# Another order of work in the slots of a four-layer sequence kernel: experts, PDE step, attention, rotation

## What was changed

Only offsets and the cutting of pieces change; every operation is there before and after. The attention of group 0 begins at slot 50 instead of 48, and the other back parts move with it. Group 3 is prepared from slot 5 instead of 8, group 4 from 14 instead of 12, group 7 from 45 instead of 46. The first wave of experts runs in slots 10 to 23 (before 8 to 23), the second in 24 to 40 (23 to 40). The first two waves' scatters move from slots 7 and 10 to 5 and 11. The two gathers of a group go from offsets -4 and -3 to -5 and -2. The combination is cut in two halves at -1 and 0, and the PDE's five pieces become seven. GpSimd's grid products go from offset 1 to 6, behind the scatters of the third wave for group 0. The second normalization's statistics go from 46 to 45, its root from 46 to 49, its transposition from 48 to 49, its low half from 49 to 52. The output product goes from 45 to 44, the feed-forward's second product from 56 to 55, the rotation from 58 to 59. The diff, cut to its core:

```diff
-ATTEND, LEAD = 48, 18
-PRE_AT = (0, 1, 3, 8, 12, 16, 42, 46)
+ATTEND = 50
+LEAD = 18
+PRE_AT = (0, 1, 3, 5, 14, 16, 42, 45)
 ...
-PRE_LATER = dict(... router=8, top=9, gap=10, gates=10, rank=12, place=13)
+PRE_LATER = dict(... router=8, top=8, gap=11, gates=10, rank=12, place=13)
-MOE_FROM, MOE_TO = (8, 23, 40, 71), (23, 40, 71, 116)
-SCATTER_AT = (7, 10, 30, 60)
+MOE_FROM = (10, 24, 40, 71)
+MOE_TO = (23, 40, 71, 116)
+GATHER = (-5, -2)
+COMBINE = (-1, 0)
+SOURCES = 1
+SHIFTED = 2
+EDGES = 3
+CROSS = 3
+MIXED = 4
+UPDATE = 5
+CLIPPED = 5
+POOL_PRODUCTS = 6
+PDE_AT = 4
+STATS_AT = (6, 45)
+ROOT_AT = (6, 49)
+APPLY_AT = (7, 47)
+LN_AT = (9, 49)
+SPLIT_AT = (10, 52)
+QK_AT = (11, 13)
+V_AT = 16
+SPREAD_AT = (14, 15)
+K_HEADS_AT = (17, 17, 22, 25)
+Q_HEADS_AT = (20, 24, 28, 31)
+TURN_CX = 43
+BIAS_AT = 44
+OUT_AT = 44
+SO_FAR_AT = 47
+F1_OFF = 54
+F2_AT = 55
+ROTATE_AT = 59
+STORE_AT = 60
+SCATTER_AT = (5, 11, 30, 60)
 ...
-        QK_AT, V_AT, PDE_AT, LN_AT, TURN_CX, OUT_AT, F2_AT = (11, 13), 15, 4, (9, 48), 44, 45, 56
 ...
# SyncE: spread 13, 15 -> 14, 15; heads of K 16, 17, 22, 26 and of Q 20, 24, 28, 32 -> as above
# GpSimd
-                    n = of_back(s, k - 4)
+                    n = of_back(s, GATHER[k])
                     if n is not None:
                         gather(n, k, dst)
-                n = of_back(s, 1)
+                n = of_back(s, POOL_PRODUCTS)
                 if n is not None:
                     pde_products(n)
 ...
-                n = of_back(s, 46)
+                n = of_back(s, ROOT_AT[1])
                 if n is not None:
                     norm_root(n, 1)
 ...
# VectorE
                 for which in range(2):
-                    n = of_back(s, LN_AT[which] + 1)
+                    n = of_back(s, SPLIT_AT[which])
                     if n is not None:
                         norm_split(n, which)
-                    n = of_back(s, (6, 46)[which])
+                n = of_back(s, STATS_AT[1])
+                if n is not None:
+                    norm_stats(n, 1)
+                for half in range(2):
+                    n = of_back(s, COMBINE[half])
                     if n is not None:
-                        norm_stats(n, which)
-                for piece in range(5, 0, -1):
-                    n = of_back(s, piece)
+                        combine(n, half)
+                for off, piece_of in ((SOURCES, pde_sources), (SHIFTED, pde_shifted), (EDGES, pde_edges), (CROSS, pde_cross),
+                                      (MIXED, pde_mixed), (UPDATE, pde_update), (CLIPPED, pde_clipped)):
+                    n = of_back(s, off)
                     if n is not None:
-                        pde(n, piece)
-                n = of_back(s, 0)
-                if n is not None:
-                    combine(n)
+                        piece_of(n)
+                n = of_back(s, STATS_AT[0])
+                if n is not None:
+                    norm_stats(n, 0)
```

More of the change, by code:

```diff
@@ L49 @@
 GMAX = max(b - a for a, b in WAVES)
-ATTEND, LEAD = 48, 18
-PRE_AT = (0, 1, 3, 8, 12, 16, 42, 46)
+ATTEND = 50
+LEAD = 18
+PRE_AT = (0, 1, 3, 5, 14, 16, 42, 45)
 PRE_SOON = dict(stats=0, norm=0, turn=1, istats=1, coef=2, apply=2, router=3, top=3, gap=4, gates=4, rank=5, place=6)
-PRE_LATER = dict(stats=0, norm=1, turn=3, istats=4, coef=5, apply=6, router=8, top=9, gap=10, gates=10, rank=12, place=13)
+PRE_LATER = dict(stats=0, norm=1, turn=3, istats=4, coef=5, apply=6, router=8, top=8, gap=11, gates=10, rank=12, place=13)
 SOON = 3
-MOE_FROM, MOE_TO = (8, 23, 40, 71), (23, 40, 71, 116)
+MOE_FROM = (10, 24, 40, 71)
+MOE_TO = (23, 40, 71, 116)
 RUNS = (0, 1)
-SCATTER_AT = (7, 10, 30, 60)
+GATHER = (-5, -2)
[28 more added lines that the diff above has]
+SCATTER_AT = (5, 11, 30, 60)
 CLEAR_AT = (0, 2, 8, 20)
@@ L99 @@
 BLOCKS_IN = [[i for i in range(NB) if block_slot(i) == s] for s in range(SLOTS)]
-F1_OFF = 54
 def of_pre(s, piece):
@@ L579, in _ @@
                         block_load(i)
-                for at, which in ((13, 0), (15, 1)):
-                    n = of_back(s, at)
+                for which in range(2):
+                    n = of_back(s, SPREAD_AT[which])
                     if n is not None:
                         to_spread(n, which)
-                n = of_back(s, 15)
+                n = of_back(s, min(K_HEADS_AT[0], Q_HEADS_AT[0]))
                 if n == 0:
                     sp.wait_ge(blocks_zero, 4)
-                for at, j in ((16, 0), (17, 1), (22, 2), (26, 3)):
+                for j, at in enumerate(K_HEADS_AT):
                     n = of_back(s, at)
@@ L591, in _ @@
                         head_rows(n, j, 0)
-                for at, j in ((20, 0), (24, 1), (28, 2), (32, 3)):
+                for j, at in enumerate(Q_HEADS_AT):
                     n = of_back(s, at)
@@ L601, in _ @@
                     load(f2[:], a["L2_cond_W2"].rearrange("(t p) d -> p t d", p=P), f2_in)
-                n = of_back(s, -4)
+                n = of_back(s, GATHER[0])
                 if n is not None:
                     load_xb(n)
-                n = of_back(s, 60)
+                n = of_back(s, STORE_AT)
                 if n is not None:
@@ L798, in _ @@
                 for which in range(2):
-                    n = of_back(s, (7, 47)[which])
+                    n = of_back(s, APPLY_AT[which])
                     if n is not None:
@@ L970, in _ @@
                 for k, dst in enumerate((r0, r1)):
-                    n = of_back(s, k - 4)
+                    n = of_back(s, GATHER[k])
                     if n is not None:
                         gather(n, k, dst)
-                n = of_back(s, 1)
+                n = of_back(s, POOL_PRODUCTS)
                 if n is not None:
                     pde_products(n)
-                n = of_back(s, 6)
+                n = of_back(s, ROOT_AT[0])
                 if n is not None:
@@ L980, in _ @@
                 for step in range(2):
-                    n = of_back(s, 58 + step)
+                    n = of_back(s, ROTATE_AT + step)
                     if n is not None:
                         rotate(n, step)
-                n = of_back(s, 44)
+                n = of_back(s, BIAS_AT)
                 if n is not None:
                     input_and_bias(n)
-                n = of_back(s, 46)
+                n = of_back(s, ROOT_AT[1])
                 if n is not None:
@@ L990, in _ @@
                 for step in range(4):
-                    n = of_back(s, 47 + step)
+                    n = of_back(s, SO_FAR_AT + step)
                     if n is not None:
@@ L1196, in expert_rows, with combine @@
                 V.tensor_tensor(yrow[i % ROW_BUFS][:], ps_o[:, 0:D], b2_b[:, bass.ds(expert[i] * D, D)], ALU.add).then_inc(y_done, 1)
-            def combine(n):
-                dve.wait_ge(xb_in, 16 * (n + 1))
-                dve.wait_ge(gathered, 2 * GB * 16 * (n + 1))
+            def combine(n, half):
+                if half == 0:
+                    dve.wait_ge(xb_in, 16 * (n + 1))
+                    dve.wait_ge(gathered, 2 * GB * 16 * (n + 1))
                 for b in range(GB):
[L1202 to L1207, removed]
+                    if half == 0:
+                        V.scalar_tensor_tensor(f[:, b, :], r0[:, b, :], gates[:, 0, n * GB + b:n * GB + b + 1], xb[:, b, :],
+                                               ALU.mult, ALU.add).then_inc(f_half, 1)
+                    else:
+                        dve.wait_ge(f_half, GB * n + b + 1)
+                        V.scalar_tensor_tensor(f[:, b, :], r1[:, b, :], gates[:, 1, n * GB + b:n * GB + b + 1], f[:, b, :],
+                                               ALU.mult, ALU.add).then_inc(f_done, 1)
             def edges(t, w):
@@ L1212, in edges @@
                 return bass.AP(v.tensor, v.offset, [list(v.ap[0]), list(v.ap[1]), [D - w, 2], [1, w]])
-            def pde(n, piece):
-                k = 11 * n
[L1216 to L1252, removed]
@@ new lines, in pde_sources, with pde_shifted, pde_edges @@
+            def pde_sources(n):
+                dve.wait_ge(f_done, GB * (n + 1))
+                V.tensor_tensor(rb[:], f[:], bc(g_b2[:], GB), ALU.mult).then_inc(pde_v, 1)
+                V.tensor_tensor(ua[:], f[:], bc(ag[:, 0, :], GB), ALU.mult).then_inc(pde_v, 1)
+            def pde_shifted(n):
+                dve.wait_ge(pde_v, 11 * n + 1)
+                V.tensor_tensor(u_[:, :, 1:D - 1], rb[:, :, 2:D], rb[:, :, 0:D - 2], ALU.subtract).then_inc(pde_v, 1)
+            def pde_edges(n):
+                k = 11 * n
+                V.tensor_tensor(eu[:], edges(rb, 3), cst[:, K_GE:K_GE + 6].rearrange("p (s k) -> p s k", s=2)
+                                .unsqueeze(1).broadcast_to([P, GB, 2, 3]), ALU.mult).then_inc(pde_v, 1)
+                dve.wait_ge(pde_v, k + 4)
+                V.tensor_reduce(u_[:, :, 0:D:D - 1], eu[:], AX.X, ALU.add).then_inc(pde_v, 1)
+                dve.wait_ge(pde_v, k + 5)
```

(27 more changed lines are left out.)

## The program it belongs to

```python
# layer 0
h = layernorm(x) * ln_g + ln_b
h_norm = (h - h.mean(1)) * rsqrt(h.var(1) + 1e-8)
h = h_norm * gamma[subject] + beta[subject]          # from a small style network
gates, idx = top_k(softmax(h @ router_w), 2); gates /= gates.sum(-1)
hid = relu(einsum('nd,edf->nef', h, exp_w1) + exp_b1)
x = x + sum over the two experts of gate * (hid @ exp_w2 + exp_b2)
# layer 1   (grad: central differences, one-sided at the edges)
Af, Bf = A_grid * x, B_grid * x
df = -(grad_x(Af0) + grad_y(Af1)) + 0.5 * (grad2_x(Bf0) + grad2_y(Bf1) + 2 mixed derivatives of Bf2)
x = maximum(x + df * dt, 0)
# layer 2
h = layernorm(x); Q, K, V = h @ Wq + bq, h @ Wk + bk, h @ Wv + bv
x1 = x + softmax(causal(Q K^T / sqrt(8))) V @ Wo + bo
x2 = x1 + gelu(layernorm(x1) @ W1 + b1) @ W2 + b2
x = x + gate * (x2 - x)
# layer 3
x0, x1, x2, x3 = x[..., 0::4], ...
out = (x0 ct + x1 st, -x0 st + x1 ct, x2 cp + x3 sp, -x2 sp + x3 cp)
```

## Baseline

| | |
|---|---|
| median of 3 runs | 776.72 us (775.8 to 781.7) |
| the profiled execution | 779.07 us, span 777.3 us, granted clock 0.934 |
| busy share of the span | PE 75%, PE weight loads 58%, DVE 51%, ACT 44%, POOL 39% |
| chain that ended last, by engine | PE 40%, DVE 19%, POOL 14%, issue 9%, ACT 7%, DMA 5% |

### Its profile

The page is one execution under the profiler, slowest core; times in us unless marked ns, Lnnn a source line. Parts: engine busy times, 40 slices in busy tenths (PEclk is TensorE's granted clock), DMA queues, the critical chain, the costliest instruction groups (busy, mean ns, idle before and its releaser), DMA issues.

```text
span 777.3 us, 15035 instructions
## 1 busy us (share of the span) xinstructions
PE 584.5 (75%) x4270; PEld 449.3 (58%) x4270; DVE 394.3 (51%) x1238; ACT 342.4 (44%) x848; POOL 302.1 (39%) x366
## 2 busy tenths in 40 slices
PE   1242757888677779899979979978958969898733
PEld 1242646777576668677757756755635636555522
DVE  3170437226325555764583574586595694645220
ACT  1231324454354246446637446545435435553621
POOL 2134584036724240711622630650560751504162
PEclk9999977799979799999999999999989979999967
DMA  6904733465467457765743853652543531553000
GB/s 192 289 20 127 210 106 113 128 179 157 146 183 221 126 161 209 213 171 150 220 134 100 248 159 100 202 155 72 156 133 82 184 111 58 166 148 95 1 13 14
DMA packets 103987, 109.85 MB, mean 141 GB/s; under 512 B 14132, under 2 KB 66148, under 8 KB 103908
## 3 DMA queue, kind: packets, MB, share of 16 engines
q1 hardware_dynamic: 97884, 97.14, 43.0%
q0 software_dynamic: 4096, 8.40, 3.8%
q10 hardware_dynamic: 1928, 3.35, 1.4%
HBM read 76.85 MB, written 31.98 MB: 140 GB/s over the span
## 4 chain that ended last, share of the span: by engine, by line
PE 40%; DVE 19%; POOL 14%; issue 9%; ACT 7%; DMA 5%; SPq 4%; DVEq 1%; ACTq 0%; POOLq 0%
PE ps_h L1483 8%; PE ps_o L1492 6%; POOL hs L856 5%; PE ps_m L1623 4%; SPq L465 4%; POOL raw L870 3%; PE ps_c L1587 2%; PE ps_s L1548 2%; PE ps_x L1571 2%; DVE mx L1279 2%; PE ps_s L1549 2%; PE ps_x L1573 2%; PE ps_x L1572 2%; DMA raw<-ys,pos 2%; DVE f L1202 1%
## 5 line engine op out<-in xcount | busy, mean ns | idle before, releaser
L755 ACT ACTIVATE pt<-ps_x 128x512 f32<-128x512 f32 x128 | 76.2, 595 | 149.9 <-PE ps_x L1573 148.7
L713 ACT ACTIVATE hid<-ps_h,cols 128x128 f32<-128x128 f32 x368 | 104.8, 368 | 72.6 <-PE ps_h L1483 71.4
L1279 DVE TENSOR_REDUCE mx<-ps_s 128x4 f32<-128x512 f32 x128 | 87.4, 683 | 94.7 <-PE ps_s L1549 94.7
L1483 PE MATMUL ps_h<-ht,w 128*128 128x128 f32 x736 | 113.9, 304 | 18.2 <-ACT hid L713 9.0
L1492 PE MATMUL ps_o<-w,hid 128*128 x736 | 107.7, 294 | 16.4 <-DVE yrow L1196 15.5
L1483 PEld LDWEIGHTS ps_h<-ht,w 128*128 128x128 f32 x736 | 101.3, 213 | 31.9 <-ACT hid L713 15.3
L1492 PEld LDWEIGHTS ps_o<-w,hid 128*128 128x128 f32 x736 | 98.9, 209 | 18.6 <-issue 18.4
L1196 DVE TENSOR_TENSOR yrow<-ps_o,b_b 128x128 f32<-128x128 f32 x92 | 26.5, 288 | 148.9 <-PE ps_o L1492 145.1
L856 POOL DMA_INDIRECT hs<-hrow,pos x64 | 63.7, 995 | 74.7 <-DVE pos L1181 57.1
L870 POOL DMA_INDIRECT raw<-ys,pos x64 | 62.1, 970 | 62.7 <-DMA ys<-yrow 44.8
L1549 PE MATMUL ps_s<-kb,qs 128*128 128x512 f32 x128 | 77.4, 605 | 0.0
(11 more groups left out here) (239 smaller groups left out, 1126.1 us busy)
## 6 DMA issues: line engine op xcount, KB each, us to landing
w<-in_L_cond_exp_w SPq DMA_DIRECT2D x92, 256.0 KB
kb<-k_spread SPq DMA_DIRECT2D x128, 64.0 KB, 2.0
qs<-q_spread SPq DMA_DIRECT2D x32, 256.0 KB, 3.0
qb<-q_spread SPq DMA_DIRECT2D x128, 64.0 KB
ks<-k_spread SPq DMA_DIRECT2D x32, 256.0 KB
rows<-hs SPq DMA_DIRECT2D x92, 64.0 KB
ys<-yrow SPq DMA_DIRECT2D x92, 64.0 KB
q_spread<-q_h SPq DMA_DIRECT2D x16, 256.0 KB, 4.2
```

Source lines behind the costliest of these rows:

```text
L713: ins = act.activation(hid[i % 2][:, j, :], ps_h[r % 2][:, j * BLK:(j + 1) * BLK], ACT.Relu, bias=cols[:, bass.ds(expert[i] * FT + (R_B1 + ...
L755: act.activation(flat(pt[u % PT_BUFS]), ps_x[:], ACT.Exp).then_inc(exp_done, 1)
L1279: V.tensor_reduce(mx[q % 2][:, b, :], ps_s[:].rearrange("p (i t) -> p i t", i=RG), AX.X, ALU.max).then_inc(mx_done, 1)
L1483: mm = pe.matmul(ps_h[r % 2][:, j * BLK:(j + 1) * BLK], w1[i % W1_BUFS][:, j * P:(j + 1) * P], ht[i % 2][:], start=True, stop=True)
```

## Expected

No single engine is full; five engines' in-order queues hold each other up. Sum: 776.7 - 10 - 4 + 5 + 2, about 770, with 1 or 2 us more possible; predicted 768 us, 8 times in 10 between 752 and 787.

## On the chip

The edit saved 7.0% of the run time.

| | before | after |
|---|---|---|
| median | 778.88 us (775.8 to 781.7, 4 runs) | 731.52 us (720.9 to 737.58, 4 runs) |
| the profiled execution, its span | 779.07 us, 777.3 us | 720.9 us, 719.1 us |
| granted clock | 0.934 | 0.966 |
| PE busy | 584.5 us, 4270 matmuls | 561.2 us, 4270 matmuls |
| DVE busy | 394.3 us, 1238 instructions | 379.1 us, 1238 instructions |

One more run of the kernel before was taken beside the changed one, so that its median over four runs is 778.88 us and not 776.72. The changed kernel is faster: the ratio is 0.9296, with a 95% interval of 0.9196 to 0.9396, about 55 us.

The account below looks back on a forecast made before the run.

Parts of the forecast that it names:

- The spreading of VectorE's work: Combination and wide PDE work over more slots: about 10 us back behind the experts, about 4 in the two groups before.
- the run of 11 us: VectorE's combination, low half and three wide PDE operations, 568.23 to 579.2 us, nearly unbroken, ahead of score maxima PE awaits.
- the earlier preparation of group 3: In the head: may give 1 or 2 us more, outside the sum of about 770.
- 2 us against them for the second normalization's root: The root, now behind two blend steps, costs about 2 us at the end.
- The cost forecast for group 0: Grid products behind all third-wave scatters make PE and VectorE wait: 5 us, 2.50 for products, about as much for the chain.
- The rival of the forecast: Group 0's stall delays group 1's gather 12 us, smoothing returns 3: about 788 us; slower by over 1%: 0.22.
- the smoothing: Spreading VectorE's run; in the rival it gives back only 3 us, as the score loop sets PE's waits.

## Review

### Why the prediction was right in direction and wrong in size

The forecast was 768 us, between 752 and 787; the kernel took 731.5 us, with a ratio of 0.930 (0.920 to 0.940) to before. Two orders of work made most of the gain, in about equal parts. Put back alone in the changed kernel, the order of the head (the preparations of groups 3, 4 and 7, the first two waves of experts and their scatters) made it 743.2 us (ratio 0.960), and the order of VectorE and GpSimd together (combination, wide PDE operations, gathers, grid products, second normalization) made it 743.2 us as well (0.959). The later offsets (V, output product, second statistics, the feed-forward's second product) made it 736.6 us (0.948). SyncE's order alone (726.7 us, 0.939) and GpSimd's alone (723.8 us, 0.938) made nothing that can be told from the changed kernel's own spread. The three losses add up to 0.078 of the time of before and the whole gain is 0.070, where each ratio is uncertain by 0.005 to 0.010. That the parts simply add is not shown: no run put two of the three back together.

The mechanism that the traces show in the first two: an engine that takes its work in order waited, or ran long, at an operation of one group, while PE needed the next small result of another group from the same list.

1. **The spreading of VectorE's work was the right step, sized too small.** The forecast said that VectorE's run of operations between score maxima holds PE up; it gave back half of PE's idle time behind the experts, 10 us of 20.9 in 80 us, and 4 us in the two groups before, 14 in all. In the matching stretch PE's idle time did halve, from 28.5 of 130 us to 14.6 of 110. But 25.8 us of the gain between score products lie in the groups beside the experts, where the forecast had 4, and the order of VectorE and GpSimd together is worth about 23 us by the ratios, with an uncertainty of about 9. What the sum had wrong is that it took the run of 11 us, which has one score maximum inside it, as work. It was in part a collision. These are the first of the three wide operations before and after (count, then shortest, median and longest in ns):

```profile
L1218 DVE TENSOR_TENSOR raw<-f,g_b x8: 693/1746/1769, 186.6 to 629.3; 128x512 f32<-128x512 f32 x8
```

```profile
L1246 DVE TENSOR_TENSOR raw<-f,g_b x8: 682/1075/2783, 177.7 to 579.0; 128x512 f32<-128x512 f32 x8
```

   The second (L1219, L1247) went from 1.53 to 0.68 us in the median, the third (L1221, L1251) from 1.74 to 0.68. With VectorE's order alone put back the last two stayed at 0.68 us and the kernel took 736.1 us. With GpSimd's old order as well they went to 1.53 and 1.73 us, each ended 0.54 us after a wide GpSimd operation, VectorE was busy 15.2 us longer with the same instructions, and the kernel took 743.2 us; the intervals of these two times overlap, so the price of the collision is shown by the durations and not by the end. The Trainium skill says why in "SBUF — State Buffer", sections "Who interferes with whom" and "Summary: rules for kernel authors": a VectorE instruction with two inputs in SBUF contends with a GpSimd instruction that reads SBUF, and the second one blocks until the first is done. The trace agrees: the operations with two SBUF inputs stretched from 0.68 to 1.53 us and more, and the score maxima, which read PSUM, took 0.69 us before and 0.68 after. The trace of before could have told it beforehand, since the same form (L1228) took 0.69 us a few lines further on.

2. **The head was priced at 1 or 2 us and is worth 16 to 23.** The forecast counted the earlier preparation of group 3 as 1 or 2 us outside its sum, and looked at the third wave's scatters and not at the second's. With the old head put back the kernel took 743.2 us: 23 us more by the ratios, with an uncertainty of about 9, and 19.4 and 16.5 us more than the two kernels on the same chip that had GpSimd's and SyncE's order alone put back. Before the change VectorE waited 3.45 us for a root of group 4 and 7.69 us for the coefficients of group 3. On GpSimd these stood behind 8 and 12 of the second wave's 16 scatters (85 to 114 us, about 1.27 us from one to the next, with clearings of 1.82 us between them), and the experts' rows stood behind VectorE's waits. These are the rows of before, VectorE's and GpSimd's:

```profile
99.93 1.28 DVE L1082 TENSOR_SCALAR xpre<-xpre,mv,rs 128x128 f32<-128x128 f32 x4 [3.45 <-POOL rs L829]
100.96 0.28 DVE L1196 TENSOR_TENSOR yrow<-ps_o,b_b 128x128 f32<-128x128 f32 x1
108.93 1.20 DVE L1103 TENSOR_SCALAR ha<-ha,in_s,in_t 128x128 f32<-128x128 f32 x4 [7.69 <-POOL in_t L847]
```

```profile
85.31 0.96 POOL L856 DMA_INDIRECT hs<-hrow,pos  x1 [16.65 <-DVE pos L1181]
...
98.85 1.04 POOL L829 TENSOR_TENSOR rs<-ve,neg_half 128x4 f32<-128x4 f32 x1
...
108.69 0.20 POOL L847 TENSOR_TENSOR in_t<-style,in_ms 128x4 f32<-128x4 f32 x1
```

   After the change the coefficients of group 3 stand ahead of these scatters, which themselves begin at 72.7 us instead of 85.3:

```profile
70.64 0.20 POOL L875 TENSOR_TENSOR in_t<-style,in_ms 128x4 f32<-128x4 f32 x1
70.77 1.80 POOL L924 MEMSET qb<- 128x2048 f32 x1
72.75 1.04 POOL L884 DMA_INDIRECT hs<-hrow,pos  x1 [0.17 <-issue]
```

   The last expert block of the first wave leaves VectorE at 129.5 us instead of 145.2. Earlier preparations and later first waves are both needed: with the preparations alone put back there was a wait of 7.70 us for the coefficients (739.9 us), with the first waves alone one of 11.87 us for group 4's root (739.3 us). That these waits are the whole of the head's gain is not shown; a wait of 3.37 us for a root, of group 5, is there after the change too.

3. **The later offsets had no term in the sum.** The forecast counted them as neutral, with 2 us against them for the second normalization's root. Those 2 us did not show: the tail behind the last score product went from 56.1 to 54.9 us. With V, the output product, the second statistics and the feed-forward's second product put back the kernel took 736.6 us, ratio 0.948 against 0.930. That they have a share is shown; its size, 8 to 15 us by what it is compared with, and which of them does it are open.

4. **The cost forecast for group 0 was right as a wait; the sum missed what stands against it.** The forecast put the grid products behind the third wave's scatters at 5 us. PE did wait 9.0 us there, in place of one wait of 7.8 us before the change. With GpSimd's order put back the wait was gone and the first scores came 9.6 us earlier, but the last ones no earlier (664.5 against 664.2 us), and the kernel took 723.8 us. The wait was not absorbed on the way: the lead was still 7.8 us at group 4's first scores, and was lost behind them, where groups 4 to 7 took 8.0 us longer and VectorE waited 2.90 and 2.67 us for gathered rows. So GpSimd's new order costs about as much at the start as it gains in the later groups. A kernel with GpSimd's new order and only group 0's products ahead of the scatters, which might keep both, was not run.

5. **The clock paid as well, which the sum left out.** PE ran the same 4270 matmuls in 561.2 us instead of 584.5, at a mean granted clock of 0.966 instead of 0.934. In the stretch from group 4's scores on the clock was 0.93 before, where PE idled 28.5 of 130 us, and 1.00 after, where it idled 14.6 of 110; that made 6.1 of the 20 us. In the first stretch of the experts (60 to 160 us before, 60 to 145 us after, with 389 and 385 matmul records) it was 0.85 before and 0.94 after, and PE's busy time there fell from 65.62 to 58.40 us. The Trainium skill, "TensorE: Matmul & The Clock Gate", section "Part 1: The HAM clock gate (the "warmup" mystery)", says that the lower of the two levels, 1.2 and 2.4 GHz, is the default and that activity releases the throttle; the rows of these two stretches agree in that the clock rose where PE idled less. In the last stretch it hardly moved (0.92 before, with 36.8 of 127 us idle, and 0.91 after, with 33.5 of 124).

The rival of the forecast, that group 0's stall holds up the groups behind it, that the score loop itself sets PE's waits and that the smoothing gives back only 3 us, is refuted: group 1's first scores came at 314.8 us instead of 331.6, the mean period of groups 1 to 3 (from a group's first scores to the next group's) went from 63.6 to 58.3 us, and it was 63.6 us again with VectorE's and GpSimd's order put back.

### What to carry to other kernels

In a kernel of in-order queues, read for each engine the waits of every stage, also of the one that the change seems to touch least; here a small operation on GpSimd that stood among scatters of 1.27 us and clearings of 1.82 us held VectorE up for 7.69 us, and the experts' rows behind it. Compare the time of one form of instruction in different places before it is taken as work: the operation that took 0.68 us in one place and 1.75 in another had a neighbour on GpSimd. In the stretch where PE's idle time halved, its clock rose from 0.93 to 1.00 with it, so that the gain was 20 us and not the 13.9 us of idle time alone. And a run that puts one set back and ends at the same time need not mean that the set does nothing: GpSimd's order cost 9.6 us at the first scores and gave 9.9 back by the last.

### What the runs showed of the hardware

A write of GpSimd's, too, seems to have held VectorE up. After the change a conversion on VectorE that takes 0.17 us otherwise took 2.49, from 65.60 to 68.09 us, while GpSimd cleared a buffer from 66.24 to 68.06 us. VectorE's timeline, then GpSimd's:

```profile
64.79 0.17 DVE L1209 CAST pos<-pos_f 128x8 uint32<-128x8 f32 x1
...
65.60 2.49 DVE L1209 CAST pos<-pos_f 128x8 uint32<-128x8 f32 x1
```

```profile
66.24 1.82 POOL L924 MEMSET qb<- 128x2048 f32 x1
```

The ends agree. The same conversion was long, 2.40 to 2.49 us, in each of the six kernels in which it fell on this clearing, and in none of the four others. It is not so for all of VectorE's operations: an addition of a row from PSUM (L1224) took its usual 0.29 us at 78.95 us, inside another clearing (77.58 to 79.40 us). No run here took the clearing away, so the cause is read from the timing alone.
